# A cross-attention and mixture-of-experts layer: a deeper ring of expert blocks, unchecked block addresses, and two iterations in another order

## The diff under test

The ring gets twenty slots in place of twelve. The addresses of the first four blocks of a phase are read into registers ahead of the waits for the zeroing and the scatter. The run-time checks of addresses and experts go. In iteration 0 the PE makes the keys of batch A + 1 ahead of `turn_max`, with four dummy matmuls behind them, and DVE makes the low parts of the queries behind the second half of the maxima. In the last iteration the PE turns the hidden rows of batch R into the bank PJ instead of TR, the norm turn of batch C comes ahead of the second half of the scores, the projection of C ahead of the last values, and the router logits of R behind them; the ranks of R come after the iteration, and ACT and DVE follow that order.

```diff
-    HR = 12
+    HR = 20
+        def hidden_bank(b):
+            return PJk if B - 3 <= b < B - 1 else TRk
...
+            def load_addresses(p, n):
+                some = range(n, min(n + 4, NBP[p]))
+                _, values = nc.values_load_multi_w_load_instructions(
+                    ra[0:1, p, some.start:some.stop], (mybir.EngineType.SP,), min_val=0, max_val=E * CAPR - P,
+                    skip_runtime_bounds_check_because="a block starts at most CAPR - P rows into its expert's range")
+                rows.update(zip(some, values))
             def load_block(j):
...
+                if n % 4 == 0 and n:
+                    load_addresses(p, n)
...
                 sp.wait_ge(s("v_be"), 2 * p + 1)
+                load_addresses(p, 0)
                 sp.wait_ge(s(f"d_z{p}"), 16)
...
+                            be[0:1, p, some.start:some.stop], (mybir.EngineType.PE,), min_val=0, max_val=E - 1,
+                            skip_runtime_bounds_check_because="DVE takes the minimum with E - 1")
```

On the PE, in slots 3 to 7 of an iteration:

```diff
                             c_hidden_turn(R)
+                        if i == B - 1:
+                            c_norm_turn(C)
...
-                            c_norm_turn(C)
-                        if isR:
+                            if i < B - 1:
+                                c_norm_turn(C)
+                            else:
+                                c_project(C)
+                        if isR and i < B - 1:
                             c_logits(R)
...
                             pv(i, 3)
-                        if isC:
+                        if isC and i < B - 1:
                             read("v_qL", A)
                             c_project(C)
+                        if i == B - 1:
+                            c_logits(R)
+                        if i == 0:
+                            read("v_va", A)
+                            a_keys(A + 1)
+                            keep_warm(4, RT)
                         if isM:
                             read("v_slot", R - 1)
                             turn_max(M)
-                        if A + 1 < B:
+                        if A + 1 < B and i:
                             read("v_va", A)
                             a_keys(A + 1)
-                        if isR:
+                        if isR and i < B - 1:
...
                             r_ranks(R)
```

On the PE, after the last iteration:

```diff
             block_step(1)
             c_norm_turn(B - 1)
+            c_hidden_turn(B - 2)
+            r_ranks(B - 3)
             block_step(2)
+            pe.wait_ge(s("a_hT"), B - 1)
             c_project(B - 1)
-            c_hidden_turn(B - 2)
             block_step(3)
...
-            pe.wait_ge(s("a_hT"), B - 1)
             r_ranks(B - 2)
```

On ACT, where in the last iteration `norm_high(C)` also moves up behind `hidden_high(R)` and `gate_exp(R)` down behind `out_copy(i, 1)`:

```diff
             block_step(1)
+            hidden(B - 2)
             norm_high(B - 1)
-            hidden(B - 2)
+            hidden_high(B - 2)
             block_step(2)
-            hidden_high(B - 2)
```

On DVE:

```diff
-                        if isA:
+                        if isA and i:
                             queries_low(A)
                     if f == 6:
                         if isM and i >= 0:
                             maxima(M, 1)
+                        if i == 0:
+                            queries_low(A)
                     if f == 7:
-                        if isR:
+                        if isR and i < B - 1:
                             route_choice(R)
                         if isC:
                             residual(C)
+                        if i == B - 1:
+                            route_logits(R)
...
-            slots(B - 3)
             normalise(B - 1)
             hidden_offset(B - 2)
+            route_choice(B - 3)
+            slots(B - 3)
             block_step(2)
```

More of the change, by code:

```diff
@@ L246, in _ @@
             rows = {}
-            def load_block(j):
[L249 to L254, removed]
+            def load_addresses(p, n):
[4 more added lines that the diff above has]
+                rows.update(zip(some, values))
+            def load_block(j):
+                p = phase_of_block(j)
+                n = j - NBP[0] * p
+                if n % 4 == 0 and n:
+                    load_addresses(p, n)
                 if j >= HR:
@@ L539, in c_hidden_turn @@
                 pe.wait_ge(s("a_hn"), b + 1)
-                turn4(TRk, lambda h, k: xr[:, TH * b + h, k * P:(k + 1) * P]).then_inc(s("p_hT"), 1)
+                turn4(hidden_bank(b), lambda h, k: xr[:, TH * b + h, k * P:(k + 1) * P]).then_inc(s("p_hT"), 1)
             def c_logits(b):
@@ L577, in block_step @@
                         _, values = nc.values_load_multi_w_load_instructions(
-                            be[0:1, p, some.start:some.stop], (mybir.EngineType.PE,), min_val=0, max_val=E - 1)
+                            be[0:1, p, some.start:some.stop], (mybir.EngineType.PE,), min_val=0, max_val=E - 1,
+                            skip_runtime_bounds_check_because="DVE takes the minimum with E - 1")
                         experts.update((NBP[0] * p + a, v) for a, v in zip(some, values))
@@ L609, in read, with keep_warm @@
                     pe.wait_ge(s(name), per * (b + 1))
-            def keep_warm(n):
+            def keep_warm(n, bank=SC[3]):
                 for _ in range(n):
-                    pe.matmul(SC[3][:, :], warm[:, 0:P], warm[:, :], start=True, stop=True)
+                    pe.matmul(bank[:, :], warm[:, 0:P], warm[:, :], start=True, stop=True)
             pe.wait_ge(s("c_warm"), 1)
@@ L784, in hidden_high @@
                     act.wait_ge(s("p_lg"), b)
-                act.activation(hT[:, :, :], TR[:, :], ACT.Copy).then_inc(s("a_hT"), 1)
+                act.activation(hT[:, :, :], hidden_bank(b), ACT.Copy).then_inc(s("a_hT"), 1)
             def max_copy(b):
@@ L865, in _ @@
                             hidden_high(R)
+                        if i == B - 1:
+                            norm_high(C)
                         if isA:
@@ L884, in _ @@
                             out_copy(i, 1)
+                        if i == B - 1:
+                            gate_exp(R)
                         if i == -1:
```

## The computation

```python
x = x + xattn(layernorm(x), ctx_1024, ctx_1024, Wq, bq, Wk, bk, Wv, bv, Wo, bo, masks)
h = layernorm(x)
probs = softmax(h @ router_w + router_b)
idx = argmax(probs); gate = probs[idx]
x = x + gate * (h @ expert_w[idx] + expert_b[idx])
```

## Where the time went without the edit

| | |
|---|---|
| median of 3 runs | 226.4 us (224.93 to 226.42) |
| profiled execution | 226.55 us, of which the span (first to last instruction) is 224.6 us |
| mean granted TensorE clock | 0.969 of full speed |
| instructions | 4998 |

### Its profile

One profiled execution on the slowest core, in us unless ns is written; L12 is line 12 of the kernel. 1 busy time (PEld: TensorE's weight loads), 2 busy tenths in 40 slices (PEclk: granted clock), 3 DMA queues, 4 the chain that ended last, 5 costly groups with the idle time before them and its releaser, 6 DMA issues.

```text
span 224.6 us, 4998 instructions
## 1 busy us (share of the span) xinstructions
PE 195.3 (87%) x1652; PEld 135.7 (60%) x1652; DVE 137.3 (61%) x479; ACT 124.4 (55%) x273; POOL 69.6 (31%) x106
## 2 busy tenths in 40 slices
PE   7999896999999999999999899888799783698740
PEld 2757564666676766767767555555688572587530
DVE  4488854689668867885982973974667460314220
ACT  2574665575775676586487365275547341537420
POOL 6312610040110330121130040130444577456472
PEclk9999997999999999999999999999999999599996
DMA  6899400005000010010010010013631433535110
GB/s 218 292 345 350 131 4 0 3 3 193 1 3 0 4 47 3 0 52 0 3 49 3 0 47 3 0 50 98 186 101 53 124 104 97 141 106 155 39 39 0
DMA packets 14649, 17.12 MB, mean 76 GB/s; under 512 B 2686, under 2 KB 12957, under 8 KB 14624
## 3 DMA queue, kind: packets, MB, share of 16 engines
q1 hardware_dynamic: 11698, 10.67, 15.9%
q0 software_dynamic: 2208, 4.24, 5.2%
q10 hardware_dynamic: 720, 1.91, 2.3%
HBM read 10.43 MB, written 8.21 MB: 83 GB/s over the span
## 4 chain that ended last, share of the span: by engine, by line
PE 69%; DVE 11%; issue 6%; ACT 5%; another core or an unknown queue 2%; DMA 2%; POOL 2%; POOLq 0%; SPq 0%; ACTq 0%; DVEq 0%
PE ps L424 14%; PE ps L603 11%; PE ps L534 6%; PE ps L494 6%; DVE nm L1058 6%; PE ps L490 6%; PE ps L418 5%; PE ps L464 4%; PE ps L505 4%; PE ps L587 4%; PE ps L468 3%; ACT pr L740 2%; DMA ctxs<-in_ctx_dram 2%; PE ps L601 2%
## 5 line engine op out<-in xcount | busy, mean ns | idle before, releaser
L740 ACT ACTIVATE pr<-ps 120x512 f32<-120x512 f32 x64 | 33.0, 602 | 19.3 <-PE ps L494 19.3
L1058 DVE TENSOR_REDUCE nm<-ps 128x4 bf16<-128x480 f32 x64 | 37.6, 650 | 5.0 <-PE ps L468 4.0
L366 POOL DMA_INDIRECT out_dram<-ob,hb x30 | 29.6, 985 | 19.7 <-DVE ob L1091 12.2
L1091 DVE SCALAR_TENSOR_TENSOR ob<-ps,hb,ob 128x256 f32<-128x256 f32 x30 | 14.0, 482 | 29.6 <-PE ps L603 18.3
L603 PE MATMUL ps<-ew,bT 128*128 x120 | 32.1, 393 | 0.0
L352 POOL TENSOR_TENSOR rs<-ve,mhalf 128x2 f32<-128x2 f32 x8 | 5.7, 708 | 72.8 <-DVE ve L938 72.8
L720 ACT ACTIVATE bT<-ps 128x256 f32<-128x256 f32 x30 | 11.3, 380 | 29.8 <-PE ps L587 14.4
L603 PEld LDWEIGHTS ps<-ew,bT 128*128 128x128 f32 x120 | 21.7, 199 | 1.9
L587 PE MATMUL ps<-identf,hb 128*128 128x128 f32 x60 | 12.2, 289 | 10.7 <-ACT bT L720 6.1
L328 POOL TENSOR_TENSOR rs<-ve,mhalf 128x2 f32<-128x2 f32 x8 | 5.7, 707 | 47.7 <-DVE ve L938 44.6
L490 PE MATMUL ps<-tT,sel 128*120 128x512 bf16 x64 | 18.6, 405 | 0.4
(11 more groups left out here) (143 smaller groups left out, 373.9 us busy)
## 6 DMA issues: line engine op xcount, KB each, us to landing
hb<-rows_by_expert SPq DMA_DIRECT2D x30, 130.0 KB
rows_by_expert<-zer SPq DMA_DIRECT2D x2, 1040.0 KB, 9.5
xr<-in_x_dram SPq DMA_DIRECT2D x8, 256.0 KB, 4.7
ew<-in_expert_w_dram SPq DMA_DIRECT2D x2, 1024.0 KB, 10.4
ctxs<-in_ctx_dram ACTq DMA_DIRECT2D x1, 840.0 KB, 4.9
out_dram<-ob,hb POOLq DMA_INDIRECT x30
w_nat<-in_Wk_dram ACTq DMA_DIRECT2D x1, 256.0 KB, 3.4
w_nat<-in_Wq_dram ACTq DMA_DIRECT2D x1, 256.0 KB, 4.3
```

The lines of the kernel that those rows point to most:

```text
L366: pool.indirect_dma_start(out_rows, bass.IndirectOffsetOnAxis(ap=hb[:, j % HR, C_ID:C_ID + 1].bitcast(U32), axis=0), ob[:, j % HR, :], Non ...
L740: act.activation(pr[:, r, :, :], SC[r][0:S, :], ACT.Exp, scale=SCALE).then_inc(s("a_exp"), 1)
L1058: v.tensor_reduce(nm[:, b % 2, h, :, 2 * r:2 * r + 2], SC[r][:, 0:G * S].rearrange("p (c e s) -> p c e s", c=KC, e=2), AX_X, ALU.max, nega ...
```

## Timing with the edit

The edit saved 1.3% of the run time.

The changed kernel takes 223.72 us (median of seven runs, 221.88 to 225.32), the one before 226.26 (seven runs, 224.72 to 226.86): ratio 0.987, 95% interval 0.9837 to 0.9903. The profiled execution is the lowest of the seven: 221.88 us, span 220.0.

The account below looks back on a forecast made before the run. It took POOL's long run of issues plus pauses to bound the tail, after nearly gapless PE work. 226.55 - 2.1 - 0.5 + 0.1 = 224.05, 223.9 against the median, 223.7 with a possible restart gain; range 220.8 to 225.6 us.

Parts of the forecast that it names:

- Iteration 0, 2.1 us: First attention iteration: earlier maxima, with keys and dummy matmuls holding the PE's clock, save 2.1 us (bounds 0.45 to 2.2).
- Last iteration, 0.5 us: Last attention iteration and blocks' start: the turn of batch 7 gains 1.65 us, mostly lost again; 0.5 us saved.
- In DVE ... 0.1 to 0.2 early, and the choice about 0.4: DVE before POOL's long run: batch 7's residual to batch 6's logits 0.1 to 0.2 us early, choice about 0.4.
- The stall of 0.5 on block 4's four checks: PE at the expert blocks' start: block 4 loses a 0.5 us stall on its four run-time checks.
- Checks, 0: Expert blocks on PE and SP: removing run-time checks gains 0 beyond the last iteration's 0.5 us; bounds 0 to 2.3.
- ring, 0: SP's block loads: twenty slots and early addresses gain 0, since nobody waits for a block's rows; at best 2.0 us.
- The 0.1 us for more semaphores at the end: Kernel end: twenty semaphores in place of twelve, paired, cost about 0.1 us.
- The tail as start, plus issues, plus pauses: Expert blocks: the end is POOL's long-run start, plus 1.29 us per issue, plus some 2 us per pause.
- rival (a): Tail: POOL's first long run goes on into the second, one pause fewer, 2.0 us less: 221.7 us; chance 0.20.
- (b): Tail: POOL's first store, 0.4 us later, decides the end, without pauses: 224.8 us; chance 0.12.
- (d): Tail: early loads beside the stores bring stops sooner, adding two POOL pauses: 228.3 us; chance 0.08.
- (c): Iteration 0: the clock still falls despite the dummies, leaving 0.45 us of gain there: 225.5 us; chance 0.10.

Follow-up runs that it names:

- second run of the changed kernel: The whole changed kernel run once more, nothing altered, against the kernel before: median 223.64 us, ratio 0.9898; its profiled execution took 223.3 us.
- first run of the changed kernel: The whole change as first measured against the kernel before: median 223.72 us, ratio 0.987; its profiled execution took 221.88 us.

## Looking back

### Why the prediction was right or wrong

The time (223.7 for 223.72) and the sign were right, the sum behind it only partly: two terms were too large, the checks and the ring were put at nothing, and the errors nearly cancel. That the time fits to 0.02 us is luck.

- **Iteration 0, 2.1 us.** Mechanism right, term too large: 1.6 measured, 1.87 in the trace. L504 comes at 38.30, of which 0.32 is this run's later start, so 0.23 behind the 37.75 forecast: I gave the dummies 0.86 us and let them end ahead of the maxima; they took 1.03 and held L487 up. The 0.86 is only their share of the chain: the four of the warm-up take 1.03 in the timeline of the kernel before, too. And I took the fall for certain in the kernel before. With a fall in three executions of four, as in four traces, the mean would be 0.2 + 0.75 x 1.6 = 1.4, an estimate inside the measured 0.9 to 2.2.
- **Last iteration, 0.5 us.** The first half of the step held: the turn of batch 7 1.65 earlier forecast, 1.5 measured; the projection unmoved. What failed is "In DVE ... 0.1 to 0.2 early, and the choice about 0.4": the long run starts 0.07 earlier at most than in the old order without checks. The stall of 0.5 on block 4's four checks, which I booked here, belongs to the checks: in the old order the long run starts at 93.26 with them (the runs of iteration 0 and of the ring alone; 93.46 in the trace of the kernel before), at 92.95 without them (the run of the checks alone and the whole change with the last iteration taken back). I also had the culprit only half: with the hidden turn out of the way the residual moved 1.3 us, though the routing logits stayed ahead of the normalisation. And I missed that the clock can fall behind the new order: four traces of seven.
- **Checks, 0, and ring, 0.** Each alone can't be told from nothing; taken back singly from the finished change they cost 1.5 and 1.2 us, so putting both at nothing is the step that failed. Of the checks 0.3 us is seen, ahead of the long run; the rest may lie in the pauses (7.3 us in the second run of the changed kernel, 8.1 before), whose length differs by 1.5 us between two runs of the changed kernel, and one trace of each can't place it. No engine waited visibly for a ring slot but SP, 16.8 us in the run with twelve. How the ring is worth 1.2 us stays open, and so does whether it needs the checks gone. The 0.1 us for more semaphores at the end is in no row: from the end of POOL's last store to the end of the span it is 4.1 us before, 4.0 and 4.1 with twenty slots.
- **The tail as start, plus issues, plus pauses.** Held: the second run has 168.83, 41.3 us of issues and four pauses, ending at 217.40 (217.9 forecast). The lowest run came near the number of rival (a), 221.88 for 221.7, but not by its mechanism: the pause ahead of the slots of batch 7, which (a) does away with, is there (1.74 us at 176.80), and it is the later ones that shrank, so that 5.7 us are left.
- **Rivals.** (b) is refuted: the first store does come later (87.02 for 85.88 behind the first scatter, 1.1 us and not 0.4), yet the long run starts earlier and POOL keeps its pauses. (d) is refuted by the runs of the ring. (c), the clock that falls, was wrong for iteration 0, where none of ten traces with the reorder falls; a fall of that kind shows 120 us later, in four of seven.

### What to carry to other kernels

An order that moves idle time on TensorE has to be costed with the clock that may fall behind it, and that fall differs from execution to execution: look for it in several traces, not in one. A part that shows nothing alone may still cost something when it is taken out of the finished change, so a term of "0, hidden by another" should be tested both ways, with enough runs to tell the two apart. And where one engine's issues set the pace of a tail, price those issues first: here they are worth, with the stops and the clock behind them, seven times the whole change.

### What the runs showed of the hardware

- The granted clock falls, or not, behind the same idle time of the same order: 0.59 and 1.00 behind 1.88 us in iteration 0; 0.50 and 1.00 behind 1.37 + 0.60 us in the last. The fall in iteration 0 cost 1.5 to 1.7 us.
- At the start eight key matmuls took between 1.12 and 2.03 us, with a granted clock of 1.00 in the rows each time and 0.22 to 0.99 us of waiting ahead; neither sorts them.
- While POOL issues indirect stores without a break, the other engines stop: DVE up to 4.91 us, ACT up to 7.62 us, SP down to one instruction per 0.7 us between 182.4 and 188 us, all in the first run of the changed kernel. With more bytes stored by SP there is none of it. What the engines share with POOL's issues no run here shows.
